# The opening of a language-model tower: other orders for the second and third tile, following rows by transfers, shorter norms

**Trace summary.** One profiled execution on the slowest core, in us unless ns is written; L12 is line 12 of the kernel. 1 busy time (PEld: TensorE's weight loads), 2 busy tenths in 40 slices (PEclk: granted clock), 3 DMA queues, 4 the chain that ended last, 5 costly groups with the idle time before them and its releaser, 6 DMA issues.

```text
span 341.1 us, 7984 instructions
## 1 busy us (share of the span) xinstructions
PE 291.4 (85%) x3329; PEld 150.4 (44%) x3329; DVE 216.5 (63%) x450; ACT 154.2 (45%) x288; POOL 119.4 (35%) x107
## 2 busy tenths in 40 slices
PE   8994829089989998987999997989899997997595
PEld 2452416045454544535364445453435554434413
DVE  1285195828876655999283969696829736247734
ACT  1023323155564346546474646264847525533150
POOL 4631062546533263362222259422222800003300
PEclk9997678789999799999999999999999999999769
DMA  7400000110000020000000000000000000000000
GB/s 276 141 4 3 0 0 2 38 38 3 3 2 2 0 79 3 2 2 2 3 2 0 2 2 2 3 0 17 3 2 2 2 2 11 9 0 2 0 15 15
DMA packets 3523, 5.92 MB, mean 17 GB/s; under 512 B 2577, under 2 KB 2593, under 8 KB 3489
## 3 DMA queue, kind: packets, MB, share of 16 engines
q0 software_dynamic: 768, 2.62, 2.7%
q1 hardware_dynamic: 2576, 1.85, 1.6%
q10 hardware_dynamic: 144, 0.95, 0.7%
HBM read 4.90 MB, written 0.52 MB: 16 GB/s over the span
## 4 chain that ended last, share of the span: by engine, by line
PE 52%; DVE 16%; issue 5%; POOL 4%; ACT 3%; ACTq 0%; DVEq 0%; POOLq 0%
PE O L1124 11%; PE SS L1093 6%; PE O L1135 5%; PE M L1146 4%; DVE nw L788 4%; PE SS L1101 2%; PE Q L1039 2%; PE M L1185 2%; DVE t L751 2%; PE Q L1172 2%; PE Q L1067 2%; DVE o L793 1%; PE M L1153 1%; POOL qr L322 1%; ACT pT L537 1%
## 5 line engine op out<-in xcount | busy, mean ns | idle before, releaser
L537 ACT ACTIVATE pT<-SS,shift 128x768 f32<-128x768 f32 x64 | 57.6, 900 | 41.6 <-PE SS L1117 41.4
L322 POOL TENSOR_TENSOR qr<-t 128x1024 f32<-128x1024 f32 x15 | 35.4, 2358 | 57.3 <-DVE t L754 57.2
L1093 PE MATMUL SS<-qT,kT 64*64 64x256 f32 x512 | 46.3, 418 | 9.3 <-ACT pT L537 9.1
L329 POOL TENSOR_TENSOR qs<-qr,qstat 128x1024 f32<-128x1024 f32 x14 | 26.8, 1911 | 67.8 <-DVE qstat L687 67.8
L799 DVE TENSOR_TENSOR h<-h,M 128x64 f32<-128x64 f32 x15 | 3.3, 221 | 51.5 <-PE M L1153 46.3
L1124 PE MATMUL O<-pT,vw 128*32 128x512 f32 x240 | 32.6, 614 | 0.0
L788 DVE SCALAR_TENSOR_TENSOR nw<-nw,r 128x512 f32<-128x512 f32 x16 | 31.1, 1946 | 0.6
L751 DVE TENSOR_TENSOR t<-Q,early 128x1024 f32<-128x1024 f32 x16 | 19.5, 1221 | 18.7 <-PE Q L1039 18.7
L1135 PE MATMUL O<-pT,vw 64*32 64x256 f32 x480 | 29.0, 388 | 0.0
L1093 PEld LDWEIGHTS SS<-qT,kT 64*64 64x64 f32 x512 | 14.9, 137 | 30.3 <-issue 23.6
L1101 PE MATMUL SS<-qT,kT 64*64 64x128 f32 x512 | 27.9, 279 | 0.0
(11 more groups left out here) (223 smaller groups left out, 527.1 us busy)
## 6 DMA issues: line engine op xcount, KB each, us to landing
early<-in_early ACTq DMA_DIRECT2D x1, 932.0 KB, 5.4
late<-in_late SPq DMA_DIRECT2D x1, 718.0 KB, 6.7
proj<-in_proj SPq DMA_DIRECT2D x1, 546.0 KB, 5.3
out_h<-h SPq DMA_DIRECT2D x4, 128.0 KB, 2.0
emb<-in_table,idx POOLq DMA_INDIRECT x16, 2.9
emb<-in_table SPq DMA_DIRECT2D x4, 5.0 KB
idx<-in_tok SPq DMA_DIRECT2D x1, 8.0 KB, 3.7
```

Source lines behind the costliest of these rows:

```text
L322: pool.tensor_tensor(qr[u % 2][:, :, :], t1[u % 2][:, :, :], t2[u % 2][:, :, :], ALU.add).then_inc(s_qr, 1)
L329: pool.tensor_tensor(qs[u % 2][:, :, :], qr[u % 2][:, :, :], qstat[u % 2][:, 4, :].unsqueeze(2).broadcast_to([P, H, D]), ALU.mult).then_in ...
L537: act.activation(pT[u % 2][:, k].rearrange("p r j c -> p r (j c)"), SS[:, :, 0:J * KEYS], ACT.Exp, bias=shift[:, 1:2]).then_inc(s_p, 1)
L1093: pe.matmul(both[cols, r, :, 0:P], keys[rows, at:at + D], qt[rows, 2 * k:2 * k + 2, :], start=True, stop=False, skip_group_check=True)
```

**Timings so far.**

- time, median of 3 runs: 343.39 us (342.6 to 344.12)
- profiled execution: its time / its span: 342.99 us / 341.1 us
- TensorE (PE) busy: 291.4 us, 85% of the span
- VectorE (DVE) busy: 216.5 us, 63%
- ScalarE (ACT) busy: 154.2 us, 45%
- GpSimd (POOL) busy: 119.4 us, 35%
- mean granted TensorE clock: 0.944
- chain that ended last: PE 52%, DVE 16%, issue 5%, POOL 4%, ACT 3%

**Reference program.**

```python
# x: (4, 512) tokens; B, S, C, D, H = 4, 512, 5, 64, 16; float32
h = sum(emb_table[x_pad[:, i:S + i], i] for i in range(C))      # token i steps on, its i-th row of 64
n = (h - mean(h)) / sqrt(var(h) + 1e-5)
q, (k, v) = n @ wq.T, split(n @ wkv.T)                          # 16 query heads, one key head, one value head
q, k = rmsnorm(rope(q)) * wqn, rmsnorm(rope(k)) * wkn
p = softmax(q @ k.T / 8, where 0 <= row - column <= 128)
h = h + concat_heads(p @ v) @ wo.T
n = (h - mean(h)) / sqrt(var(h) + 1e-5)
h = h + shared_mlp(n) + sum(w_e * expert_e(n) for the best 2 of 4 experts by softmax(n @ gW + gb))
```

**Change tried.**

- The row sums of batches 1 to 3 leave TensorE: SyncE's queue copies the four shifted pieces into a new SBUF tile `near`, and GpSimd adds them to the first (`add_rows`).
- In the opening, tile 0's query addition on GpSimd comes ahead of the first key's, its scaling on VectorE ahead of batch 0's remaining norm, and its transposes ahead of the key's. One more warming product is issued.
- Tile 1's queries are projected a second time, into O, for their squares (`square_first(1)`); its transposes go to SS. Tile 0's weighing and division are moved out of u = 1. Tile 2's transposes move from before unit 1 of tile 1 to before its unit 3. The norm of batch 1 moves into the opening.
- The norms drop the operations that scaled the mean and added the epsilon: these go into the next operation or into the logarithm's bias.

```diff
             sp.dma_start(late[:, :], late_d).then_inc(s_late, 16)
+            sp.wait_ge(s_pad, 16 * B)
+            for b in range(1, B):
+                sp.wait_ge(s_emb[b], 16 * TILES)
+                if b > 1:
+                    sp.wait_ge(s_plus, 4 * (b - 1))
+                for i in range(1, C):
+                    sp.dma_start(near[0:P - i, i - 1], emb[i:P, b, 0:TILES, i * D:(i + 1) * D]).then_inc(s_near, 16)
+                    sp.dma_start(near[P - i:P, i - 1],
+                                 emb[0:i, b, 1:TILES + 1, i * D:(i + 1) * D]).then_inc(s_near, 16)
...
+            def add_rows(b):
+                pool.wait_ge(s_emb[b], 16 * TILES)
+                pool.wait_ge(s_near, 16 * 8 * b)
+                pool.tensor_tensor(h[:, b, :, :], emb[:, b, 0:TILES, 0:D], near[:, 0], ALU.add).then_inc(s_plus, 1)
+                for i in range(1, C - 1):
+                    pool.wait_ge(s_plus, 4 * (b - 1) + i)
+                    pool.tensor_tensor(h[:, b, :, :], h[:, b, :, :], near[:, i], ALU.add).then_inc(s_plus, 1)
...
             gather(1)
+            add_turned(0)
             turn_first_keys()
-            add_turned(0)
+            add_rows(1)
             turn_keys(0)
...
+                elif s == 3 and b + 2 < B:
+                    add_rows(b + 2)
...
-            def square_first():
-                act.wait_ge(s_q0, 1)
-                act.activation(qsq[0][:, :, :].rearrange("p (r a) d -> p r (a d)", r=2), SS[:, :, :],
+            def square_first(u):
+                act.wait_ge(s_q0, u + 1)
+                src = SS[:, :, :] if u == 0 else O[:, 1:3, :]
+                act.activation(qsq[u][:, :, :].rearrange("p (r a) d -> p r (a d)", r=2), src,
                                ACT.Square).then_inc(s_qsq, 1)
...
-                link(dve.tensor_scalar(stat[:, 6, t], stat[:, 5, t], 1.0 / D, None, ALU.mult))
-                link(dve.tensor_tensor(xc[:, t, :], src, spread(stat[:, 6, t], D), ALU.subtract))
+                link(dve.scalar_tensor_tensor(xc[:, t, :], spread(stat[:, 5, t], D), -1.0 / D, src, ALU.mult, ALU.add))
...
-                link(dve.reduce_sum(stat[:, 0, t], sq[:, t, :], AX.X))
-                dve.tensor_scalar(stat[:, 1, t], stat[:, 0, t], D * LN_EPS, None, ALU.add).then_inc(s_xask, 1)
+                dve.reduce_sum(stat[:, 0, t], sq[:, t, :], AX.X).then_inc(s_xask, 1)
...
+            scale_early(0)
             centre(0, rest)
             deviation(rest)
-            scale_early(0)
             norm_scale("XT", 0, rest)
             turn(1)
+            query_sums(1)
             add_early(1)
             key_sums(0)
-            query_sums(1)
-            key_root(0)
             query_root(1)
             scale_early(1)
+            key_root(0)
             turn(2)
+            dve.wait_ge(s_plus, 4)
+            centre(1)
+            deviation()
+            norm_scale("XT", 1)
...
-                if u >= 1:
+                if u == 0:
+                    divide(0)
+                elif u >= 2:
                     divide(u - 1)
...
-            keep_warm(3)
-            transpose_first_k()
+            keep_warm(4)
             transpose_early(0, 0)
             transpose_early(0, 1)
+            transpose_first_k()
             pe.wait_ge(s_far, 2)
             scores(0, 0)
+            transpose_x("XT", 0, range(1, TILES))
             scores(0, 1)
-            scores(0, 2)
-            transpose_x("XT", 0, range(1, TILES))
-            scores(0, 3)
             was_read("XT", 0)
             pe.wait_ge(s_qread, 1)
             project_q(1).then_inc(s_q, 1)
+            pe.wait_ge(s_qT, 2)
+            project_q(1, O[:, 1:3, :]).then_inc(s_q0, 1)
+            scores(0, 2)
             project_kv(0)
+            scores(0, 3)
             pe.wait_ge(s_qread, 2)
             project_q(2).then_inc(s_q, 1)
-            transpose_k(0)
+            pe.wait_ge(s_kpre, 1)
+            pe.wait_ge(s_p, UNITS)
+            pe.wait_ge(s_qsq, 2)
+            weigh_own(0, DN)
+            weigh_own(0, VA)
+            weigh_own(0, VB)
             transpose_early(1, 0)
             transpose_early(1, 1)
+            weigh_side(0, DN, 0).then_inc(s_side, 1)
+            weigh_side(0, VA, 1).then_inc(s_side, 1)
+            weigh_side(0, VB, 0).then_inc(s_side, 1)
+            pe.wait_ge(s_side, 1)
+            weigh_side(0, DN, 1).then_inc(s_dn, 1)
+            transpose_k(0)
+            pe.wait_ge(s_side, 2)
+            weigh_side(0, VA, 0).then_inc(s_side, 1)
+            pe.wait_ge(s_side, 3)
+            weigh_side(0, VB, 1).then_inc(s_pv, 1)
             for u in range(U):
...
-                if 0 < u < U - 1:
+                if 1 < u < U - 1:
                     pe.wait_ge(s_qs, u)
                     pe.wait_ge(s_qread, min(u + 3, U))
                     transpose_q(u + 1, 0)
                     transpose_q(u + 1, 1)
-                if s == 0 and b + 1 < B:
-                    pe.wait_ge(s_emb[b + 1], 16 * TILES)
-                    shift_rows("EM", b + 1)
-                elif s == 1 and b + 1 < B:
+                if s == 1 and b + 1 < B:
                     transpose_x("XT", b + 1)
...
+                if u == 1:
+                    pe.wait_ge(s_qs, 1)
+                    pe.wait_ge(s_qread, 4)
+                    transpose_q(2, 0)
+                    transpose_q(2, 1)
                 if u:
                     scores(u, 3)
+                if u == 1:
+                    was_read("XT", 1)
+                    pe.wait_ge(s_qT, 6)
+                    project_q(4).then_inc(s_q, 1)
```

More of the change, by code:

```diff
@@ L37 @@
                            ("sin", TILES * D), ("kcos", TILES * D), ("ksin", TILES * D), ("qn", D), ("kn", D),
-                           ("far", 6 * D)])
+                           ("far", 6 * D), ("eps", 2)])
 LATE, LATE_W = _columns([("wo", PAIRS * D), ("eW2", E * EH2), ("sW3", D), ("eW3", 2 * P), ("eb1", E),
@@ L65, in _fills @@
               ("L2", f), ("L0", f)]
-    top = {"EM": B, "XT": B, "KV": B, "KT": B, "yT": U, "y": U}
+    top = {"EM": 1, "XT": B, "KV": B, "KT": B, "yT": U, "y": U}
     return [(x, n) for x, n in order if 0 <= n < top.get(x, B)]
@@ L118, in build @@
         emb = sb("emb", [P, B, TILES + 1, C * D])
+        near = sb("near", [P, C - 1, TILES, D])
         early = sb("early", [P, EARLY_W])
@@ L203, in build @@
         s_emb = [sem(f"s_emb{b}") for b in range(B)]
+        s_near = sem("s_near")
+        s_plus = sem("s_plus")
         s_early = sem("s_early")
@@ L223, in build @@
         s_qsq = sem("s_qsq")
-        s_qsum = sem("s_qsum")
         s_qref = sem("s_qref")
@@ L497, in weight_exp, with root @@
                 act.activation(ge[:, 4], ge[:, 3], ACT.Exp).then_inc(s_gw, 1)
-            def root(st, n, asked, log, done):
+            def root(st, n, asked, log, done, eps):
                 act.wait_ge(asked, n)
-                act.activation(st[:, 3, :], st[:, 1, :], ACT.Ln).then_inc(log, 1)
+                act.activation(st[:, 3, :], st[:, 0, :], ACT.Ln, bias=ec("eps")[:, eps:eps + 1]).then_inc(log, 1)
                 act.wait_ge(log, n)
@@ L505, in root_x @@
             def root_x(what, n, tiles=slice(0, TILES)):
-                root(stat[:, :, tiles], norm_no(what, n), s_xask, s_xlog, s_xroot)
+                root(stat[:, :, tiles], norm_no(what, n), s_xask, s_xlog, s_xroot, 0)
             def root_k(b):
-                root(kstat, b + 1, s_kask, s_klog, s_kroot)
+                root(kstat, b + 1, s_kask, s_klog, s_kroot, 1)
             def root_q(u):
-                root(qstat[u % 2], u + 1, s_qask, s_qlog, s_qroot)
+                root(qstat[u % 2], u + 1, s_qask, s_qlog, s_qroot, 1)
             def square_q(u):
@@ L516, in square_q @@
                 if u >= 2:
-                    act.wait_ge(s_qsum, u - 1)
+                    act.wait_ge(s_qask, u - 1)
                 act.activation(qsq[u % 2][:, :, :], qr[u % 2][:, :, :], ACT.Square).then_inc(s_qsq, 1)
-            def square_first():
-                act.wait_ge(s_q0, 1)
-                act.activation(qsq[0][:, :, :].rearrange("p (r a) d -> p r (a d)", r=2), SS[:, :, :],
+            def square_first(u):
+                act.wait_ge(s_q0, u + 1)
+                src = SS[:, :, :] if u == 0 else O[:, 1:3, :]
+                act.activation(qsq[u][:, :, :].rearrange("p (r a) d -> p r (a d)", r=2), src,
                                ACT.Square).then_inc(s_qsq, 1)
@@ L528, in keep_qT @@
                     act.wait_ge(s_sc, UNITS * (u - 1))
-                src = O[:, 1 + half, :] if u < 2 else Q[:, half, :]
+                src = O[:, 1 + half, :] if u == 0 else (SS if u == 1 else Q)[:, half, :]
                 act.activation(qT[u % 2][:, 4 * half:4 * half + 4, :], src.rearrange("p (a q) -> p a q", q=P),
@@ L549, in _ @@
             keep_first_xT()
-            square_first()
+            square_first(0)
             keep_first_k()
-            root(k0stat, 1, s_k0ask, s_k0log, s_k0root)
```

(64 more changed lines are left out.)

**Forecast.** TensorE was taken as nearly always busy from about 75 to 300 us, after an opening of handovers where it stands idle. Gains of 12 + 10 + 3 - 1 = 24 us gave 319 us, range 308 to 330 us, 8 times in 10.

**After the run.** The edit saved 4.1% of the run time.

The changed kernel took 328.1 us (median of 4 runs, 324.8 to 329.61) where the kernel before, on the same chip, took 343.0: a ratio of 0.9592, 95% interval 0.9535 to 0.9648, or 14.9 us less. That is inside the range on record (308 to 330 us) but 9 us short of its point (319 us).

The account below looks back on a forecast made before the run.

Parts of the forecast that it names:

- waits of the opening: Opening: TensorE's three long waits, 8.5, 5.1 and 3.4 us, 17 us together; 12 us counted as won.
- clock: From 30 to 40 us, granted clock 0.50 after the 3.4 us wait; with that wait shorter, 3 us back.
- second projection: Opening: projecting tile 1's queries a second time costs about 1 us.
- shifted products off TensorE: Batches 1 to 3: 11.8 us of shifted products leave TensorE; 10 counted, as GpSimd's additions may hold back something else.
- shorter norms: Norms on VectorE: dropping operations gives little where VectorE isn't last; no size in the sum.
- The strongest way to a slower kernel: Batch 1's late copies make GpSimd hold back batch 0's keys and later tiles by 30 us or more: about 350 us.

**Why the prediction was right or wrong.**

The direction was right and the range held, but the forecast gain of 24 us came out as 14.9 us, and the terms of its sum were far apart from what they measured. The main cause of the shortfall is the opening: with its long waits gone, an order in ScalarE's list made TensorE wait 9.4 us for one exponential, and with that order changed the kernel took 322.4 us instead of 328.1.

The parts can be told apart by the lead: how much earlier than in the kernel before the first exponential of a tile starts, in one trace of each kernel. At the start of the last tile the changed kernel's lead was 15.7 us. The rows taken off TensorE gave 6.2 us (that part alone, on the kernel before: 336.3 us against 342.9). The new orders added 3.9 us (transfers and orders with the long norms: 332.2 us, a lead of 10.1). The short norms added 5.5 us (328.1 us). So the measured gain is mostly that of the two parts which shorten work, the products of batches 2 and 3 and the norms, and only a quarter of it that of the reordering. The shares depend on the order in which the parts are added: the short norms alone, on the kernel before, gave 6.5 us. The orders without the transfers were not run. That the range held is in part luck: the norms, put at little, brought about half of the 10 us that the opening lacked.

| step of the prediction | forecast | measured |
|---|---|---|
| waits of the opening, clock, second projection | 12 + 3 - 1 = 14 us | 3.9 us |
| shifted products off TensorE | 10 us | 6.2 us, of them 1.65 the clock |
| shorter norms | little | 5.5 us |

**The opening, the step that failed.** The prediction counted that 12 of the 17 us which TensorE waited for tile 3's turned queries, batch 0's keys and tile 0's queries would be won. These waits did go: the longest is gone but for 1.7 us one tile later, the others became 0.4 and 0.8 us, and tile 1 started 10.7 us earlier, 3.2 us of it the short norms' part. What the step missed is what TensorE would meet next. ScalarE's list has the square of tile 3's queries ahead of the exponential of tile 1's second unit, and GpSimd's list has four gathers, 4.8 us of issuing, ahead of the addition that this square needs. The kernel before had the same two orders, at a small price. Its second unit was itself held back by the wait for the turned queries, and its exponential began at 73.6 us, behind the square and the keeping of tile 2's transposes:

```profile
71.63 1.06 ACT L518 ACTIVATE qsq<-qr 128x1024 f32<-128x1024 f32 x1 [8.57 <-POOL qr L322]
...
73.55 0.90 ACT L537 ACTIVATE pT<-SS,shift 128x768 f32<-128x768 f32 x1
```

TensorE waited only 1.0 us for it, as part of tile 0's weighing stood behind that unit in its list. The chain that ended last already ran through that addition, the square and the exponential, so the profile before had the order in it. With the wait gone, and the weighing moved ahead by the change, the order became the limit, and TensorE stood for 9.4 us with the scores of that unit ready. With the square moved back the wait fell to 1.9 us and the kernel took 322.4 us; with the gathers moved back instead it took 322.2 us; with both, 319.7 us. That is close to the forecast point, but not by the forecast's sum, as the short norms are in it. The lead at tile 4 with both was that of the square alone (14.1 and 14.3 us), so it was one wait with two causes in line.

That ScalarE doesn't take a ready exponential past a square that waits is shown by the trace: scores ready at 54.2 us, the square at 61.59, the exponential at 62.55. The Trainium skill's page "PSUM — Partial Sum Buffer", section "Engine vs sequencer instructions", says the same: "ScalarE/VectorE/GpSimdE queues are strict FIFO." The trace agrees.

**The clock.** Three us were counted back for the stretch from 30 to 40 us, which ran at the lower level of 1.2 GHz. The direction was right there: that stretch now runs at 1.00, with TensorE busy for 9.9 us of it. That the shorter wait alone does it is not shown: with the transfers alone, and the wait at 3.4 us as before, the stretch had 0.67. And from 50 to 70 us, around the new wait, the clock is lower than it was (0.55 and 0.50, where the kernel before had 0.80 and 0.71), so the clock's term moved to another place.

**The products.** Ten of 11.8 us were counted. Batch 2's gave 4.3 us, with 0.9 us of it given back in the next tile when this part was run alone, and batch 3's 2.6 us. Of the 4.3 us, 1.65 are the clock's: right behind batch 2's products, in the trace of the kernel before alone, two groups of weighing products ran at the lower level (1.86 and 1.95 us instead of 1.06 and 1.04), and the kernel with the short norms alone, which keeps the shifted products, gained these 1.65 us too. So some 2.6 us came from 3.7 us of products in each of the two batches; in batch 2, TensorE then waited 0.9 us for VectorE's division. Batch 1's 4.2 us gave 0.2 us when run alone, because in the opening TensorE then only arrived earlier at a wait for VectorE (9.2 us instead of 8.5). Batch 1's were counted as if TensorE set the end there, beside a paragraph that said it didn't.

**The norms.** "Little where VectorE isn't last" was right as a sentence, and wrong in what it left out: VectorE is last in the opening, where the lead over the kernel with long norms grew by 3.8 us, and in tiles 5, 6 and 10, where it grew by 1.8 us. In tile 5 the dropped operations stood one behind the other (1.71 instead of 2.11 us from the sum to the next turn). In the opening of the kernel with long norms, one dropped operation, a 128x16 addition, took 0.73 us instead of 0.17 and ended just when an addition of GpSimd ended. Alone, the short norms took the kernel before from 342.9 to 335.1 us; as the last part they were worth 4.1 us of time (5.5 us of the lead). How much of either is work and how much the clock was not separated.

**The strongest way to a slower kernel** was that batch 1's copies come late. They did hold up GpSimd by 5.7 us, but it was done with the additions at 35.2 us, before batch 0's keys were there at 35.8, so this cost nothing.

**What to carry to other kernels.**

When a long wait goes, read the list of every engine from that point on and ask what the freed engine will wait for next: an order that cost little under the old wait (a square for two tiles ahead in front of an exponential that is due now, a block of gather issues in front of an addition) becomes the new limit. Count work taken off an engine only in the stretches in which that engine sets the end; in a stretch that waits for another engine it is worth next to nothing (0.2 of 4.2 us here). Small operations in a row on an engine that is last somewhere, in an opening above all, are worth taking out even if their busy time is small.

**What the runs showed of the hardware.**

GpSimd's additions held up VectorE's operations, tiny ones too: in the kernel before a 128x3 TENSOR_SCALAR took 2.23 us, ending just when a GpSimd addition of 2.33 us had ended, where another one took 0.17 us with GpSimd idle. The Trainium skill's page "SBUF — State Buffer", section "Who interferes with whom", describes this as an exclusive lock on ports which the two engines share, for some forms of operation; this trace agrees with it, by these durations. The timeline of the kernel before:

```profile
24.29 2.33 POOL L322 TENSOR_TENSOR qr<-t 128x1024 f32<-128x1024 f32 x1
24.43 2.23 DVE L676 TENSOR_SCALAR stat<-stat 128x3 f32<-128x3 f32 x1
```

Dropping that operation did not win its 2.23 us: with the short norms alone, the next operation on VectorE took 2.42 us in its place, beside the same addition. In the changed kernel the subtraction of batch 1's mean took 2.36 us beside a GpSimd addition of 2.35 us, where one of the same form took 0.43 us in tile 5. It stands in the wait of 3.3 us which TensorE then has for batch 1's norm.

On SyncE's queue, the second of each batch's eight copies, of 1 KB, took 6.44 to 6.47 us to issue, in all three batches, where the others took 0.7 to 0.9 us. Why was not tried; it didn't reach the end here. SyncE's timeline of the changed kernel:

```profile
17.35 0.82 SPq L276 DMA_DIRECT2D near<-emb  x1
18.21 6.44 SPq L277 DMA_DIRECT2D near<-emb  x1
24.70 0.93 SPq L276 DMA_DIRECT2D near<-emb  x1
```

The last stretch, from the last exponential's start to the end, took 43.4 us in the changed kernel's profile and 39.5 us with the gathers moved, though both have the same instructions there. Over the eight traces it ranges from 39.5 to 43.6 us. The clock differs; these are the 10 us stretches with the lowest clock in that part (changed kernel, then gathers later):

```profile
307.00:317.00 10.00, 10.00 (x24) 3.76 (x23) 5.22 (x23) 4.22 (x8) 0.00 (x0) 0.50 0.06 15
```

```profile
299.00:309.00 10.00, 8.25 (x29) 4.29 (x30) 7.75 (x28) 4.81 (x10) 0.95 (x2) 0.83 0.05 13
```

So the span of one profile can differ by some 4 us in a stretch with the same instructions, which is why the account above is taken at the start of the last tile.
